# A decoder layer on one core: other order of loads, weight splitting and dt work in the head

## What was changed

The staging tiles move from the arena into the space of the experts' weights (x of all sequences in w1_hi, the rest in w2_16), and with it the waits of `arena_free` move from the first groups to the first write of the experts' weights. conv_w is loaded first; the first group's x and conv_b come from ScalarE's queue. GpSimd zeroes the padded x tiles first. The conv weights are made and split in four chunks of 128 columns, each conv waits for its own chunk only, and the first x_lo is computed by VectorE instead of GpSimd. The dt work of all sequences, with its products on TensorE, and after it the scaling of small weights and the splitting of b2, follow behind the first group's conv 1 (`dt_all`). Only conv_b's scaling is done earlier.

```diff
+        stage_x = w1_hi[:, :, :, :].rearrange("p e f m -> p (e f m)").bitcast(F32)
+        stage_w = w2_16[:, :, :, :, :].rearrange("p e f a m -> p (e f a m)").bitcast(F32)
+        staged = {"at": 0}
+
+        def stage(*shape):
+            n = int(np.prod(shape))
+            v = stage_w[:, staged["at"]:staged["at"] + n]
+            staged["at"] += n
+            assert staged["at"] <= E * NF * D, staged["at"]
+            return v.rearrange("p (a b) -> p a b", b=shape[1]) if len(shape) == 2 else v
+
+        xT_all = stage_x.rearrange("p (s l) -> p s l", l=L)
+        in_w = stage(CONV + INNER + HEADS)
+        conv_wb = stage(TAPS, CONV)
+        conv_f = stage(TAPS, CONV)
+        z_half = stage(INNER)
+        dtw = stage(8, SEQS * HEADS)
...
-            ("conv1", 0), ("norm1", 2), ("mixed", 1), ("silu1", 0), ("xbc1", 0), ("res1", 1),
+            ("conv1", 0), ("norm1", 2), ("mixed", 1), ("silu1", 0), ("xbc1", 0), ("dt_all", 0), ("res1", 1),
...
+            load(conv_wb.rearrange("p j c -> p (j c)"), conv_w.partition_broadcast(P), "conv_w_loaded")
+            xT3 = xT.rearrange("d (s l) -> d s l", l=L)
+            load(dtb[:, :], dt_bias.partition_broadcast(P))
+            load(alog[:, :], a_log.partition_broadcast(P))
...
-            load(xT_g[0][:, :, :], xT3[:, 0:GT, :], "xT_loaded0")
-            load(dtb[:, :], dt_bias.partition_broadcast(P))
-            load(alog[:, :], a_log.partition_broadcast(P))
-            load(convb[:, :], conv_b)
+                load(xT_all[:, n * q:n * q + n, :], xT3[:, n * q:n * q + n, :], "xT_loaded")
...
-                if isinstance(g, int) and g <= 1:
-                    arena_free(sp)
...
+            for p in range(2):
+                pool.memset(x_hi[p][:, :, :].bitcast(F32), 0.0).then_inc(sem("x_zeros"), 1)
+                pool.memset(x_lo[p][:, :, :].bitcast(F32), 0.0).then_inc(sem("x_zeros"), 1)
...
-            split_x(0, 0)
...
+            act.dma_start(xT_g[0][:, :, :], xT.rearrange("d (s l) -> d s l", l=L)[:, 0:GT, :]
+                          ).then_inc(sem("xT_loaded0"), 16)
+            act.dma_start(convb[:, :], conv_b).then_inc(sem("convb_loaded"), 16)
...
-            act.wait_ge(sem("constants"), N_CONST)
-            act.wait_ge(sem("mixer_w"), 2)
-            act.activation(conv_hi[:, :, :], conv_f, ACT.Copy).then_inc(sem("mixer_high"), 1)
+            act.wait_ge(sem("x_zeros"), 4)
             split_x(0, 0)
-            act.wait_ge(sem("mixer_w"), 1)
+            for c in range(4):
+                act.wait_ge(sem("mixer_w"), c + 1)
+                act.activation(conv_hi[:, :, c * P:(c + 1) * P], conv_f[:, :, c * P:(c + 1) * P], ACT.Copy
+                               ).then_inc(sem("mixer_high"), 1)
+            act.wait_ge(sem("mixer_w"), 5)
             act.activation(z_hi[:, :], z_half, ACT.Copy).then_inc(sem("mixer_high"), 1)
-            act.wait_ge(sem("dt_prep"), 2)
-            act.activation(dtw[:, 2, :], dtw[:, 1, :], ACT.Exp).then_inc(sem("dt_exp"), 1)
-            act.activation(a_exp[:, :], alog[:, :], ACT.Exp).then_inc(sem("a_exp"), 1)
-            act.wait_ge(sem("dt_prep"), 3)
-            act.activation(dtw[:, 4, :], dtw[:, 3, :], ACT.Ln).then_inc(sem("dt_ln"), 1)
+
+            def dt_all(g, p):
+                if not isinstance(g, int) or g > 0:
+                    return
+                act.wait_ge(sem("dt_prep"), 2)
+                act.activation(dtw[:, 2, :], dtw[:, 1, :], ACT.Exp).then_inc(sem("dt_exp"), 1)
+                act.activation(a_exp[:, :], alog[:, :], ACT.Exp).then_inc(sem("a_exp"), 1)
+                act.wait_ge(sem("dt_prep"), 3)
+                act.activation(dtw[:, 4, :], dtw[:, 3, :], ACT.Ln).then_inc(sem("dt_ln"), 1)
...
-                        arena_free(act)
+                        act.wait_ge(sem("convb_half"), 1)
...
+                    if isinstance(c, int) and c == 0:
+                        act.wait_ge(sem("dt_proj"), 1)
+                        act.wait_ge(sem("mixer_low"), 5)
+                        act.wait_ge(sem("dt_split"), 3)
+                        act.wait_ge(sem("masks"), 2)
+                        act.wait_ge(sem("scaled"), N_SCALED)
...
+            def conv_weights(c):
+                w = slice(c * P, (c + 1) * P)
+                v.scalar_tensor_tensor(conv_f[:, :, w], conv_wb[:, :, w], 0.5,
+                                       in_w[:, INNER + c * P:INNER + (c + 1) * P].unsqueeze(1).to_broadcast(
+                                           [P, TAPS, P]), ALU.mult, ALU.mult).then_inc(sem("mixer_w"), 1)
+
+            def conv_low(c):
+                w = slice(c * P, (c + 1) * P)
+                dve.wait_ge(sem("mixer_high"), c + 1)
+                v.tensor_tensor(conv_lo[:, :, w], conv_f[:, :, w], conv_hi[:, :, w].bitcast(F32), ALU.subtract
+                                ).then_inc(sem("mixer_low"), 1)
+
+            conv_weights(0)
+            dve.wait_ge(sem("x_zeros"), 4)
+            dve.wait_ge(sem("x_hi"), 1)
+            v.tensor_tensor(x_lo[0][:, :, OFF:OFF + L], xT_g[0][:, :, :],
+                            x_hi[0][:, :, OFF:OFF + L].bitcast(F32), ALU.subtract).then_inc(sem("x_lo"), 1)
+            conv_low(0)
+            conv_weights(1)
+            dve.wait_ge(sem("convb_loaded"), 16)
+            v.tensor_scalar(convb_half[:, :], convb[:, :], 0.5, None, ALU.mult).then_inc(sem("convb_half"), 1)
+            conv_low(1)
+            conv_weights(2)
+            conv_weights(3)
             v.tensor_scalar(z_half, in_w[:, 0:INNER], 0.5, None, ALU.mult).then_inc(sem("mixer_w"), 1)
-            v.scalar_tensor_tensor(conv_f, conv_wb, 0.5, in_w[:, INNER:INNER + CONV].unsqueeze(1).to_broadcast(
-                [P, TAPS, CONV]), ALU.mult, ALU.mult).then_inc(sem("mixer_w"), 1)
+            conv_low(2)
+            conv_low(3)
+            dve.wait_ge(sem("mixer_high"), 5)
+            v.tensor_tensor(z_lo[:, :], z_half, z_hi[:, :].bitcast(F32), ALU.subtract).then_inc(sem("mixer_low"), 1)
...
-            dve.wait_ge(sem("mixer_high"), 1)
-            v.tensor_tensor(conv_lo[:, :, :], conv_f, conv_hi[:, :, :].bitcast(F32), ALU.subtract
-                            ).then_inc(sem("mixer_low"), 1)
-            dve.wait_ge(sem("mixer_high"), 2)
-            v.tensor_tensor(z_lo[:, :], z_half, z_hi[:, :].bitcast(F32), ALU.subtract).then_inc(sem("mixer_low"), 1)
-
-            dve.wait_ge(sem("weights"), 16 * N_WEIGHTS)
...
+            def scale_weights():
+                dve.wait_ge(sem("weights"), 16 * N_WEIGHTS)
+                for c in range(2):
...
+            def dt_all(g, p):
+                if not isinstance(g, int) or g > 0:
+                    return
+                dve.wait_ge(sem("dt_proj"), 1)
+                dtv = late[0][:, 0:SEQS * HEADS].rearrange("p (s h) -> p s h", h=HEADS)
+                dt3 = dtw.rearrange("p n (s h) -> p n s h", h=HEADS)
+                v.tensor_tensor(dt3[:, 0, :, :], dtv, dtb[:, :].unsqueeze(1).to_broadcast([P, SEQS, HEADS]), ALU.add
...
+                copy_dt(0, 0)
+                scale_weights()
+                dve.wait_ge(sem("b2_loaded"), 16)
+                b2_hi = b2_16[0:1, :, :].rearrange("p e d -> p (e d)")
+                v.tensor_scalar(b2_hi, b2_stage, W_SCALE, None, ALU.mult).then_inc(sem("b2_high"), 1)
+                dve.wait_ge(sem("b2_high"), 1)
+                v.scalar_tensor_tensor(b2_lo, b2_stage, W_SCALE, b2_hi, ALU.mult, ALU.subtract).then_inc(sem("b2_low"), 1)
...
-            pe.wait_ge(sem("xT_loaded"), 64)
-            pe.wait_ge(sem("in_w_loaded"), 16)
-            for n in range(SEQS):
-                ins = mm(late[0][:, HEADS * n:HEADS * (n + 1)], xT_all[:, n, :], in_w[:, INNER + CONV:],
-                         start=True, stop=True)
-            ins.then_inc(sem("dt_proj"), 1)
-            pe.wait_ge(sem("mixer_low"), 2)
+            def dt_all(g, p):
+                if not isinstance(g, int) or g > 0:
+                    return
+                pe.wait_ge(sem("xT_loaded"), 64)
+                pe.wait_ge(sem("in_w_loaded"), 16)
+                for n in range(SEQS):
+                    ins = mm(late[0][:, HEADS * n:HEADS * (n + 1)], xT_all[:, n, :], in_w[:, INNER + CONV:],
+                             start=True, stop=True)
+                ins.then_inc(sem("dt_proj"), 1)
...
+                    if isinstance(g, int) and g == 0:
+                        pe.wait_ge(sem("mixer_low"), c + 1)
...
+                    if isinstance(g, int) and g == 0:
+                        pe.wait_ge(sem("mixer_low"), 5)
...
-                    arena_free(pe)
+                    pe.wait_ge(sem("masks"), 2)
+                    pe.wait_ge(sem("scaled"), N_SCALED)
```

More of the change, by code:

```diff
@@ L64 @@
 NORM_FACT = float(1.0 / np.sqrt(np.float32(D)))
-N_CONST = 26
-N_WEIGHTS = 19
-N_SCALED = 8
+N_CONST = 22
+N_WEIGHTS = 18
+N_SCALED = 7
 PADS_PLANNED, N_PLAN = 3, 17
@@ L156, in decoder_layer @@
         b2_16 = sb("b2_16", [P, E, D], F16)
```

(84 more changed lines are left out.)

## What the kernel has to compute

```python
zxbcdt = einsum("bld,ed->ble", x, in_proj_w)       # z 256, xBC 512, dt 4 columns
xBC = silu(depthwise_conv1d(xBC, conv_w, taps=4, causal) + conv_b)
dt = softplus(dt + dt_bias);  A = -exp(A_log)
# scan over tokens: state = state*exp(A*dt) + (x*dt) B ;  y = C state + D x
y = rmsnorm(y * silu(z)) * norm_w;  mixer = y @ out_proj_w.T
x = layernorm(x + mixer)                            # then attention, then the experts
```

## Baseline

| | us |
|---|---|
| median of three runs (lowest, highest) | 681.75 (681.51, 683.68) |
| the profiled execution, its own time | 683.18 |
| its span | 681.3 |
| PE busy in the span | 537.7 (79%) |
| DVE busy | 466.2 (68%) |
| ACT busy | 356.8 (52%) |
| POOL busy | 407.1 (60%) |

### Profiler output for the unedited kernel

The page is one execution under the profiler, slowest core; times in us unless marked ns, Lnnn a source line. Parts: engine busy times, 40 slices in busy tenths (PEclk is TensorE's granted clock), DMA queues, the critical chain, the costliest instruction groups (busy, mean ns, idle before and its releaser), DMA issues.

```text
span 681.3 us, 17490 instructions
## 1 busy us (share of the span) xinstructions
PE 537.7 (79%) x5099; PEld 472.2 (69%) x5100; DVE 466.2 (68%) x1217; ACT 356.8 (52%) x802; POOL 407.1 (60%) x438
## 2 busy tenths in 40 slices
PE   3999999899999999953208999999999999992000
PEld 3878888777777787742107889889899899892000
DVE  1855687687878787873815787787787787782675
ACT  0445565465656565632206667667667667670133
POOL 5233245768686868667762665665565566664564
PEclk9999999899999999975557999999999999997555
DMA  7021122323232322222583322232232223222894
GB/s 259 16 56 57 48 72 75 96 81 100 77 105 73 105 68 82 64 74 78 114 123 75 83 79 65 79 87 71 72 89 72 80 74 85 81 63 65 232 279 136
DMA packets 82581, 62.83 MB, mean 92 GB/s; under 512 B 14506, under 2 KB 72498, under 8 KB 82417
## 3 DMA queue, kind: packets, MB, share of 16 engines
q1 hardware_dynamic: 62498, 39.68, 21.7%
q0 software_dynamic: 9280, 17.08, 8.1%
q10 hardware_dynamic: 10768, 5.66, 3.4%
HBM read 38.99 MB, written 25.46 MB: 95 GB/s over the span
## 4 chain that ended last, share of the span: by engine, by line
PE 53%; DVE 13%; POOL 13%; issue 12%; DMA 5%; ACT 2%; SPq 1%; POOLq 0%; ACTq 0%; DVEq 0%
POOL rows_dram L580 9%; PE bank L1257 8%; PE bank L1258 8%; PE bank L1259 8%; PE bank L1504 6%; PE bank L1503 6%; PE bank L1505 5%; DMA arena<-parts_dram 3%; PE bank L1477 3%; POOL rstd L551 2%; PE bank L1265 2%; PE bank L1507 1%; PE bank L1349 1%; DMA arena<-in_xT_dram 1%; DVE x L966 1%
## 5 line engine op out<-in xcount | busy, mean ns | idle before, releaser
L599 POOL DMA_INDIRECT parts_dram<-arena x160 | 159.5, 997 | 109.6 <-issue 60.5
L776 ACT ACTIVATE arena<-bank,b_s 128x256 f32<-128x256 f32 x320 | 132.5, 465 | 73.1 <-DVE arena L1171 61.6
L580 POOL DMA_INDIRECT rows_dram<-rows,pos x128 | 131.0, 1023 | 60.4 <-issue 35.3
L1503 PE MATMUL bank<-w,arena 128*128 x640 | 122.9, 220 | 1.8 <-DVE arena L1171 1.8
L1504 PE MATMUL bank<-w,arena 128*128 x640 | 122.2, 220 | 0.0
L1505 PE MATMUL bank<-w,arena 128*128 x640 | 121.7, 219 | 0.0
L1257 PE MATMUL bank<-arena,w_hi 128*128 128x256 f16 x320 | 88.3, 276 | 0.4
L1259 PE MATMUL bank<-arena,w_hi 128*128 128x256 f16 x320 | 88.1, 275 | 0.0
L1258 PE MATMUL bank<-arena,w_lo 128*128 128x256 f16 x320 | 88.1, 275 | 0.0
L1180 DVE TENSOR_TENSOR arena<-bank,arena 128x256 f32<-128x256 f32 x80 | 33.9, 424 | 59.6 <-PE bank L1505 59.6
L1503 PEld LDWEIGHTS bank<-w,arena 128*128 128x128 f16 x640 | 62.5, 98 | 6.9 <-issue 4.4
(11 more groups left out here) (223 smaller groups left out, 1322.9 us busy)
## 6 DMA issues: line engine op xcount, KB each, us to landing
arena<-rows_dram SPq DMA_DIRECT2D x80, 130.0 KB, 2.3
arena<-parts_dram SPq DMA_DIRECT2D x32, 256.0 KB, 5.0
w_stage<-in_w1T_dram SPq DMA_DIRECT2D x16, 256.0 KB, 3.8
w_stage<-in_w2T_dram SPq DMA_DIRECT2D x16, 256.0 KB, 3.0
parts_dram<-arena POOLq DMA_INDIRECT x160
arena<-in_xT_dram SPq DMA_DIRECT2D x4, 512.0 KB, 6.9
xT_g<-in_xT_dram SPq DMA_DIRECT2D x8, 256.0 KB, 3.8
arena<-in_x_dram SPq DMA_DIRECT2D x8, 256.0 KB, 3.0
```

Of the source, the lines that this page charges most:

```text
L580: pool.indirect_dma_start(rows_dram, bass.IndirectOffsetOnAxis(ap=pos[p][:, n:n + 1], axis=0), rows[p][:, t, k, :], None).then_inc(sem(f"r ...
L599: pool.indirect_dma_start(parts_dram, bass.IndirectOffsetOnAxis(ap=dst, axis=0), y_s[b % Y_RING][:, i, :], None, bounds_check=limit, oob_i ...
L776: act.activation(hid[p][:, f, :], hb[:, (f % 2) * STEP:(f % 2 + 1) * STEP], ACT.Gelu, bias=b1_s[:, bass.ds(ex, 1), f:f + 1].rearrange("p e ...
L1503: mm(ps, h[:, f, 1, rows_of_i], w2[:, 0, :], start=(f == 0), stop=False)
```

## Timing with the edit

The edit cost 1.8% of the run time.

| | before | after |
|---|---|---|
| median (lowest, highest), us | 681.70 (681.51, 683.68) | 694.29 (692.78, 694.70) |
| ratio to before, 95% interval | | 1.0177 (1.0154 to 1.0199) |
| profiled execution: own time, span | 683.18, 681.3 | 692.78, 691.0 |

The account below looks back on a forecast made before the run. TensorE was taken as the bound where the change acts. The last z gate at 40.0 us instead of 41.86, and some 0.3 us at the second adt wait, made 681.75 less about 2.2: 679.5 us, range 676.0 to 683.0.

Parts of the forecast that it names:

- TensorE bounds the head: Where the change acts, TensorE is the bound and nearly always busy to the groups' stage's end, so head gains are kept.
- The convolution would start near 10.5 us: First group's head: conv 0 starts near 10.5 us, about when dt started before, so starting early gains nothing by itself.
- The sum of bytes at a mean rate: Loads for the first conv: three, 1.71 MB together, at 248 GB/s have landed near 7 us.
- The dt products behind two convs: On TensorE: about 9 us instead of 13.8, the clock falling before their end; 7.2 us if it is kept.
- VectorE's chain: On VectorE after dt, near 27 us: softplus 5.2 us, small weights 1.4 us, b2 split; ends near 37.3 us.
- The b2 split would delay the end: On VectorE: xbc 2, xbc 3 and z gates queue behind it; last z gate at 40.0 us, before 41.86.
- The way to the other side: Clock falls at once, dt takes 13.8 us, VectorE's chain ends near 45 us: 684.7 us; slower by over 0.3%: 0.16.

## Looking back

### Why the prediction was wrong

The prediction was 679.5 us, in a range of 676 to 683; the kernel took 694.29 us. It forecast faster, and it was slower by 1.8%.

The main cause: the change moves the split of the experts' bias b2 behind the dt work, to 43.9 us, and SyncE waits for that split before it loads the second group's x. The x landed just before 47.76 us, its split on ScalarE held the silu of conv 3, queued behind it, and TensorE stood still for 8.8 us. A second road from the b2 split lies behind the first: VectorE's last two silu products and the z gates queue behind it, and they hold TensorE once SyncE's wait is gone. Of the 12.3 us by which the second group begins later, 2.0 were there at TensorE's first z product (38.01 us before, 39.98 after), 8.2 came with the stop, and 2.1 behind it, where the granted clock was 0.64 on average from 50 to 55 us, against 1.00 before. With b2 split before VectorE waits for dt, which clears both roads, and nothing else changed, the kernel took 684.9 us, 4.2 us over the kernel before instead of 12.6. With the first x loaded directly behind conv_w and two small loads moved back as well, it was level with the kernel before (ratio 1.0008, 0.9994 to 1.0021). With the dt work put back first, the same move of b2 took the loss from 12.5 us to 5.8.

Step by step:

- TensorE bounds the head, and what the head gives or costs is kept to the end. Right in the second half: the second group's first conv began 12.3 us later, and the time rose by 12.6. The first half failed in the changed kernel, where TensorE waited 8.8 us in the head.
- The convolution would start near 10.5 us, its loads having landed near 7. Wrong: the first x landed at 10.41 us and conv 0 began at 14.00. The sum of bytes at a mean rate didn't see that this x stood behind in_w on one queue, while the other queue's loads shared the engines. With x moved directly behind conv_w, it landed at 7.52 us and conv 0 began at 11.11. From the landing to conv 0 it was 3.6 us in both kernels, as forecast (3.5); only the landing was wrong.
- The dt products behind two convs would take about 9 us instead of 13.8, as the clock falls on the way. Right, a little low: 9.9 us from the start of the first to the end of the last, at the 2.4 GHz level until about 26 us, then at 1.2. But most of the gain was spent: the convs paid the slow clock twice, 12 products of conv 0 and about 10 of conv 2 at 0.43 us instead of 0.24, where it had been some 6 or 7 products before; the slow products of conv 2 weren't in the forecast's sum. From its first product to the first of conv 3 TensorE took 24.9 us before and 22.9 after.
- VectorE's chain (softplus, small weights, b2) would end near 37.3 us. Wrong in size: it ended at 43.9 (and its own terms add up to about 37.0). dt ended at 32.1 us, not 27, and the scaling of small weights took 2.9 us instead of 1.4: beside GpSimd's spread of dt for the scan (adt), two of its operations took 1.1 us each, where their like took 0.28.
- The b2 split would delay the end only through what queues behind it on VectorE: the silu products of the last two convs and the z gates, to 40.0 us. This is the step that failed: only VectorE's own queue was followed out of the b2 split. The road through SyncE and ScalarE was left out, at a cost of nothing, and it stopped TensorE for 8.8 us. With SyncE's wait taken out of the way alone, the second z product began at 41.5 us instead of 49.7, and the z gates ended at 47.0, as VectorE's queue alone lets them, 7 us later than forecast; TensorE waited 3.0 us for them. The kernel was then 9.7 us over before: with one road clear, the other holds.
- The way to the other side was named as the clock falling at once, for 684.7 us. The clock fell later than that, and the loss was larger and elsewhere.

That ScalarE works its queue in order is what the rows show: conv 3 had ended at about 40 us, and the first operation of its silu ran at 48.30, behind the x split that waited 7.93 us. The Trainium skill says so as well ("TensorE: Matmul & The Clock Gate", section "Architectural detail: the array is 16× 32×32, not 1× 128×128": ScalarE's and VectorE's queues are strictly first in, first out); the trace agrees.

Open: the ratio of the kernel with SyncE's wait moved (1.0132) overlaps in its interval with that of the changed kernel, so the split of the loss between the two roads rests on the traces; the two together are shown by the time. Which of the two load edits gave the last 0.4% wasn't separated. What the clock behind the stop cost, within the last 2.1 us, wasn't either.

### What to carry to other kernels

Before work is moved back in one engine's queue, list every semaphore that it raises, the old ones that the diff doesn't show too, and follow each through the queues of all engines that wait on it, DMA issuers included. A load that an in-order issuer holds behind an unrelated wait costs nothing as long as that wait ends early; find what else ends later once it doesn't. Time idle on an engine while it waits for another is the place for small preparations: here 3.5 us of work moved into it won 8.4 us.

### What the runs showed of the hardware

Full TensorE rows are no sign of a kept clock: in the changed kernel the 64 products of four columns kept TensorE busy in every microsecond, and the granted clock went from 1.00 to 0.50 in their midst all the same. In four more kernels with dt behind conv 1 it fell inside the dt products too. At the start of conv 0 the profile gives a granted clock of 1.00, while products of 512 columns stand 0.43 us apart, 0.24 us later on. The dt products of the kernel before stand 216 ns apart at a reading of 1.00, where the first 35 of the changed kernel stand about 108 ns apart at the same reading. So at the head of these traces the spacing is the better sign.

VectorE and GpSimd slowed each other. These operations of the changed kernel are alike in shape, and only those that begin while GpSimd's adt runs are long:

```profile
37.47 0.28 DVE L873 TENSOR_SCALAR out_wn<-w,normw 128x128 f32<-128x128 f32 x1
37.66 0.28 DVE L874 TENSOR_SCALAR d_diag<-ident,dcol 128x128 f32<-128x128 f32 x1
37.72 1.17 POOL L540 TENSOR_SCALAR_AFFINE_SELECT adt_hi<-dta_g 128x1024 fp32r<-128x1024 f32 x1 [26.73 <-DVE dta_g L938]
37.86 1.11 DVE L873 TENSOR_SCALAR out_wn<-w,normw 128x128 f32<-128x128 f32 x1
38.89 1.12 DVE L874 TENSOR_SCALAR d_diag<-ident,dcol 128x128 f32<-128x128 f32 x1
```

The Trainium skill ("Advanced Engine Details and Errata", section "Mode Summary") says that VectorE's second port is shared with GpSimd, and that GpSimd's instructions and VectorE's two-port instructions block each other; these rows agree. GpSimd's 3.22 us instead of 1.09, with the second group's x loaded before the b2 split, may be the same seen from the other side.

The two profiled executions differ by less than the medians. Up to the fourth group the changed kernel is 12.3 us behind; the stretch from the fourth group's first conv to the fifth's took 37.0 us in the kernel before and 34.4 us in the changed one. In it TensorE waits for VectorE ahead of the x2 transposes, 2.48 us in the kernel before and 1.23 in the changed one, first and second row below; after the longer wait the clock was down for a while (third row, window of the kernel before, TensorE alone), after the shorter it wasn't.

```profile
124.63 0.66 PE L1424 MATMUL bank<-ident,x 128*128 128x128 f32 x4 [2.48 <-DVE x L966]
```

```profile
135.68 0.66 PE L1475 MATMUL bank<-ident,x 128*128 128x128 f32 x4 [1.23 <-DVE x L1010]
```

```profile
126.00:130.00 4.00, 4.00 (x15) 0.58 0.59 145
```

In the traces of the six experiments the same stretch took 36.9 to 37.1 us three times (all with the change's order of the dt work), 35.7 twice and 34.4 once. So the change's order doesn't fix its length, and a single trace of a kernel can carry some 2.6 us of it.
